# Contexts turned early, first self maxima inside qkv's last batches, and waits by quarter of the rows

### What does this kernel compute?

```python
# first block (L0)
xq  = ada_ln(x, cond, Wss_q)            # (1 + scale) * layernorm + shift
xkv = ada_ln(ctx, cond, Wss_kv)
x   = x + softmax(q(xq) @ k(xkv).T / sqrt(32)) @ v(xkv) @ Wp + bp      # 16 heads, 77 keys
# second block (L1)
shift_a, scale_a, gate_a, shift_m, scale_m, gate_m = split(silu(cond) @ W_mod + b_mod)
h = layernorm(x) * (1 + scale_a) + shift_a
x = x + gate_a * (self_attention(h @ W_qkv + b_qkv) @ W_proj + b_proj) # 16 heads, 512 keys
x = x + cross_attention(layernorm(x) @ W_qc, layernorm(ctx) @ W_kvc) @ W_cproj + b_cproj
h = layernorm(x) * (1 + scale_m) + shift_m
x = x + gate_m * (gelu(h @ W_mlp1 + b_mlp1) @ W_mlp2 + b_mlp2)
```

### What does the change do?

- The second context is normalised, turned and modulated beside the keys and values of the first, into buffers of its own; only its split into parts comes after the first values. The context rows are loaded and their statistics taken tile by tile.
- `product` can wait before each chunk; queries, qk products and the mlp's up products wait for the chunk of the layernorm's rows that they read, and the context's keys for the chunk of the context.
- In the context attention stages the layernorm's quarter comes first in a step at g == 0, the tiles of projection are (0, 0, 2, 2) over the four groups where they were (0, 1, 2, 1), and the last batch's residual rows have a buffer of their own, in the place of the first query stack.
- Self attention's fetches of its first stacks are issued in qkv's batch 4 (of 0 to 7) where they were in batch 6, and its first maxima are spread over batches 6 and 7.
- Key, diagonal and query tiles of both context attentions and the places of the mlp's weights move, and with them the waits for a place to come free.

```diff
@@ -288,6 +288,10 @@
     def ring(self, b):
         return self.rings[b >= self.first]
 
+    def chunk(self, pe, b):
+
+        return lambda c: pe.wait_ge(*self.lo(b * KC + c))
...
-def product(e, out_ap, pairs, at_once=3):
+def product(e, out_ap, pairs, chunk_ready=None, at_once=3):
+
 
     terms = three_products(pairs)
     for i, (l, r) in enumerate(terms):
+        if chunk_ready and i % 3 == 0:
+            chunk_ready(i // 3)
         mm = e.matmul(out_ap, l, r, start=i == 0, stop=i == len(terms) - 1)
         if i < len(terms) - 1 and i % at_once == at_once - 1:
             yield
...
-        self.xn = at("prepare_context_normed", [P, TT, D], s_at(16))
-        self.xT = at("prepare_context_turned", [P, KC, CT], s_at(80))
-        self.vst = [at(f"prepare_value_rows{i}", [P, D], s_at(80) + 4 * CT * KC + i * 2 * KB) for i in range(2)]
-        self.bv = [at(f"prepare_value_bias{l}", [P, D], o) for l, o in enumerate((s_at(80) + 4 * CT * KC + 4 * KB, A_AT + 30 * KB))]
+        self.xn = [at("prepare_context_normed", [P, TT, D], s_at(16)), self.xc]
+        self.xT = [at(f"prepare_context_turned{j}", [P, KC, CT], s_at(o)) for j, o in enumerate((80, 16))]
+        self.vst = [at(f"prepare_value_rows{i}", [P, D], s_at(26 + 2 * i)) for i in range(2)]
+        self.bv = [at(f"prepare_value_bias{l}", [P, D], o) for l, o in enumerate((s_at(30), A_AT + 30 * KB))]
...
-        yield from braid(s.context(0), after(2, splits(1, 0, G)), after(2, modulations(0)))
-        yield from braid(s.keys(0), splits(1, G, G), after(1, modulations(1)))
-        yield from braid(s.values(0), modulations(2, 3), some(10, following))
-        yield from braid(s.context(1), some(4, following))
-        yield from braid(some(9, following), splits(0, 0, 2 * G))
+        yield from braid(s.turn(0), after(1 + TT, s.parts(0)), after(2, splits(1, 0, G)), after(2, modulations(0)))
+        yield from braid(s.keys(0), splits(1, G, G), s.turn(1), after(1, modulations(1)))
+        yield from braid(s.values(0), modulations(2, 3), after(1, s.modulate()), some(10, following))
+        yield from braid(s.parts(1), some(13, following), after(4, splits(0, 0, 2 * G)))
         yield from s.keys(1)
-        yield from s.values(1)
+        yield from braid(some(1, following), s.values(1))
 
     def late(self, s):
...
-            dve.wait_ge(*self.ctx_loaded(1))
             for t in range(TT):
                 r = self.rows(t)
+                dve.wait_ge(*self.ctx_loaded(t))
                 e.bn_stats(self.stats[0:r, t, :], self.xc[0:r, t, :]).then_inc(self.s_stats.sem, 1)
             dve.wait_ge(*self.s_stats(TT - 1))
...
+        def modulate():
+            act.wait_ge(*self.mod_made(1))
+            act.wait_ge(*self.t_wide(4 * KC - 1))
+            for c in range(KC):
+                for b in range(B):
+                    e.activation(self.xT[1][:, c, b * S:(b + 1) * S], self.xT[1][:, c, b * S:(b + 1) * S], ACT.Identity,
+                                 bias=k.mod_col[:, 3, c, b:b + 1],
+                                 scale=k.mod_col[:, 2, c, b:b + 1]).then_inc(self.modulated.sem, 1)
+                yield
+
+        def parts(j):
+            xh, _ = self.parts
+            if j:
+                act.wait_ge(*self.vp(TT - 1))
+            for c in range(KC):
+                act.wait_ge(*(self.modulated(c * B + B - 1) if j else self.t_wide(2 * c + 1)))
+                e.copy(xh[:, c, :], self.xT[j][:, c, :]).then_inc(self.t_hi.sem, 1)
                 yield
 
...
+    def rows(self, b):
+
+        return self.k.x if b < B - 1 else self.last_rows
...
                 return None
             if g == 0:
                 turning[b] = s.turn(b)
-                return after(1, some(1, turning[b]))
+                return some(1, turning[b])
...
             if g == 1 and b > 0:
-                s.add_base(b - 1)
                 projecting = s.project(b - 1)
             if g > 0 and b > 0:
-                tiles = (0, 1, 2, 1)[g]
-                part = after(4 if g == 1 else 0, some(tiles * 4, projecting))
+                tiles = (0, 0, 2, 2)[g]
+                part = some(tiles * 4, projecting)
                 side += [part] * tiles
             if g == 0 and b > 0:
                 side.append(after(1, base(b - 1)))
...
-            yield from braid(s.attend(n), asking, asking if g >= 2 else None,
+            yield from braid(quarter(m) if m < LAST and g == 0 else None, s.attend(n), asking, asking if g >= 2 else None,
                              after(1, s.fetch(n + 3)) if n + 3 < LAST else None,
                              s.maxima(n + self.MAX) if n + self.MAX < LAST else None,
                              s.max_rows(n + self.ROWS) if n + self.ROWS < LAST else None,
-                             s.finish(n - 1) if n else None, quarter(m) if m < LAST else None, *side)
+                             s.finish(n - 1) if n else None, quarter(m) if m < LAST and g > 0 else None, *side)
             if g == 0 and b + 1 < B:
                 s.load_values(b + 1)
+            if g == 1 and b > 0:
+                s.add_base(b - 1)
+            if n == LAST - G:
+                s.load_base(B - 1)
         s.values(LAST - 1)
-        s.load_base(B - 1)
         yield from s.finish(LAST - 1)
         yield from some(self.tail, following)
         s.add_base(B - 1)
@@ -1083,20 +1107,22 @@
...
         def load_base(b):
-            if b > 0:
+            if b == 0:
+                for done in self.freed_bias + self.freed_x:
+                    sp.wait_ge(*done)
+                e.dma_start(self.bias_tile[:], self.bp.partition_broadcast(P)).then_inc(self.bias_loaded.sem, 16)
+            elif b < B - 1:
                 sp.wait_ge(*self.x_stored(b - 1))
             else:
-                for done in self.freed_x:
-                    sp.wait_ge(*done)
-            e.dma_start(k.x[:], self.x_in[b].rearrange("(t p) d -> p t d", p=P)).then_inc(self.x_loaded.sem, 16)
+                sp.wait_ge(*self.score((LAST - G) * GH + GH - 1))
+            e.dma_start(self.rows(b)[:], self.x_in[b].rearrange("(t p) d -> p t d", p=P)).then_inc(self.x_loaded.sem(b), 16)
 
...
-                if b == B - 1:
-                    weave(some(3, following))
+                if b >= B - 2:
+                    weave(some(b - B + 3, following))
                 yield
             for t in range(NT):
                 s.value(b, t)
                 next(turning, None)
-                if b == B - 1:
-                    weave(some(3, following))
+                if b >= B - 2 and (b < B - 1 or t < 2):
+                    weave(some(b - B + 3, following))
                 yield
             weave(turning)
-            if b == B - 2:
+            if b == B - 4:
                 next(following)
...
-                side.append(some((1, 5, 3, 6, 8)[n - LAST], following))
+                side.append(some((1, 5, 4, 12, 12)[n - LAST], following))
...
-        yield from some(12, following)
+        yield from some(5, following)
...
-                            {"w_q": 32, "q": (64, 72, 48, 56), "keys": (s_at(80), s_at(80) + 4928),
-                             "diagonals": (s_at(80) + 9856, s_at(80) + 19712), "v": 12, "p": 0, "w_p": 16})
+                            {"w_q": 32, "q": (48, 56, 64, 72), "keys": (s_at(80), s_at(80) + 4928),
+                             "diagonals": (s_at(80) + 19712, s_at(80) + 9856), "v": 12, "p": 0, "w_p": 16})
...
-                               {"w_q": 0, "q": (16, 24, 48, 56), "keys": (s_at(80) + 9856, s_at(96)),
-                                "diagonals": (s_at(80), s_at(96) + 4928), "v": 44, "p": 32, "w_p": 64})
+                               {"w_q": 0, "q": (80, 88, 48, 56), "keys": (s_at(16) + 9856, s_at(96)),
+                                "diagonals": (s_at(16), s_at(96) + 4928), "v": 44, "p": 32, "w_p": 64})
...
-        l0.add_projection_weights(prepare.vp(2 * TT - 1))
+        l0.add_projection_weights(prepare.t_lo(2 * KC - 1), prepare.v_added(2 * TT - 1), *prepare.all_stored(0)[1], *prepare.all_stored(1)[1])
         late_mods = prepare.mod_product(len(SOURCES) - 1)
-        qkv.add_weights(((late_mods, l0.smax(tiles)), (l0.q_product(last),), (l0_score(last - 2),)))
+        qkv.add_weights(((late_mods, l0.smax(tiles)), (l0.q_product(last),), (l0_score(last),)))
...
-        cross.set_freed(parts=(qkv.v_product(tiles - NT),), q=((self_score(last - 2),),) * 2 + ((self_score(last),),) * 2,
-                        keys=((self_score(last - 1),), (attention.projected(tiles),)),
-                        diagonals=((self_score(last - 1),), (attention.projected(tiles),)),
+        cross.set_freed(parts=(qkv.v_product(tiles - NT),), q=((self_score(last - 1),),) * 2 + ((self_score(last),),) * 2,
+                        keys=((self_score(last - 2),), (attention.projected(tiles),)),
+                        diagonals=((self_score(last - 2),), (attention.projected(tiles),)),
```

(55 more changed lines are left out.)

42 lines of the change are left out of this document (20 added, 22 removed).

### Where does the old version spend its time?

One profiled execution on the slowest core, in us unless ns is written; L12 is line 12 of the kernel. 1 busy time (PEld: TensorE's weight loads), 2 busy tenths in 40 slices (PEclk: granted clock), 3 DMA queues, 4 the chain that ended last, 5 costly groups with the idle time before them and its releaser, 6 DMA issues. The chain is left out here.

```text
span 2658.4 us, 32309 instructions
## 1 busy us (share of the span) xinstructions
PE 2434.8 (92%) x12048; PEld 1696.6 (64%) x12048; DVE 1381.1 (52%) x2463; ACT 1027.0 (39%) x1831; POOL 586.4 (22%) x325
## 2 busy tenths in 40 slices
PE   6678999889998889999998789999989999999998
PEld 5556666568886344444444356666578888888887
DVE  4456655554445777767778456666643222222221
ACT  2535444333331445555555334343433322332231
POOL 2001211210000356666665411211010011001100
PEclk9889998999998899999999889999999999999999
DMA  6477767555556455555553367777442001101110
GB/s 227 133 181 212 226 178 211 158 174 186 182 182 175 116 121 139 144 132 120 132 129 99 120 174 208 189 189 198 148 142 68 26 30 56 56 19 38 56 40 16
DMA packets 261227, 354.19 MB, mean 133 GB/s; under 512 B 60931, under 2 KB 109147, under 8 KB 261070
## 3 DMA queue, kind: packets, MB, share of 16 engines
q1 hardware_dynamic: 259902, 348.27, 45.9%
q0 software_dynamic: 1168, 3.85, 0.4%
HBM read 233.78 MB, written 116.69 MB: 132 GB/s over the span
## 5 line engine op out<-in xcount | busy, mean ns | idle before, releaser
L1786 DVE TENSOR_REDUCE negated_max<-banks 128x1 f32<-128x512 f32 x512 | 331.0, 675 | 146.4 <-PE banks L1851 146.1
L1950 ACT ACTIVATE self_exponentials<-banks 128x512 f32<-128x512 f32 x512 | 286.2, 594 | 281.4 <-PE banks L1872 131.3
L1752 POOL TENSOR_TENSOR self_exponentials<-self_exponentials,self_exponentials 128x2048 f32<-128x2048 f32 x64 | 302.5, 4726 | 228.0 <-ACT self_exponentials L1950 228.0
L2151 PE MATMUL banks<-mlp_w_down_hi,out_parts 128*128 128x512 f32 x1024 | 333.8, 389 | 0.1
L2107 DVE TENSOR_TENSOR out_parts<-wide,out_parts 128x512 fp32r<-128x512 f32 x128 | 93.0, 727 | 378.8 <-ACT out_parts L2180 378.8
L1872 PE MATMUL banks<-self_query_stack,self_key_stack 98*128 98x512 f32 x512 | 236.4, 463 | 32.1 <-ACT self_exponentials L1950 25.5
L2170 ACT ACTIVATE wide<-banks,bias_columns 128x512 f32<-128x512 f32 x128 | 88.3, 690 | 427.9 <-PE banks L389 427.8
L1872 PEld LDWEIGHTS banks<-self_query_stack,self_key_stack 98*128 98x128 f32 x512 | 98.2, 192 | 223.1 <-ACT self_exponentials L1950 178.1
L1851 PE MATMUL banks<-self_key_stack,self_query_stack 96*128 96x512 f32 x512 | 208.1, 413 | 13.0 <-DMA self_key_stack<-k_parts_self 7.9
L2151 PEld LDWEIGHTS banks<-mlp_w_down_hi,out_parts 128*128 128x128 f32 x1024 | 192.2, 188 | 40.5 <-DVE x_rows L1233 0.5
L333 POOL TENSOR_SCALAR norm_rstd<-norm_mean_var 128x4 f32<-128x4 f32 x32 | 8.8, 274 | 909.7 <-DVE norm_mean_var L312 909.1
(11 more groups left out here) (201 smaller groups left out, 5347.9 us busy)
## 6 DMA issues: line engine op xcount, KB each, us to landing
L_query_stack<-q_parts_L SPq DMA_DIRECT2D x96, 256.0 KB, 4.6
x<-x_rows SPq DMA_DIRECT2D x24, 1024.0 KB, 4.9
norm_x<-x SPq DMA_DIRECT2D x24, 1024.0 KB, 7.6
self_query_stack<-q_parts_self SPq DMA_DIRECT2D x96, 256.0 KB, 4.0
self_key_stack<-k_parts_self SPq DMA_DIRECT2D x96, 256.0 KB, 6.3
x_rows<-x SPq DMA_DIRECT2D x24, 1024.0 KB, 6.1
cross_query_stack<-q_parts_cross SPq DMA_DIRECT2D x96, 256.0 KB, 4.8
q_parts_L<-out_parts SPq DMA_DIRECT2D x32, 512.0 KB, 3.8
```

What stands on the lines that cost most here:

```text
L1752: e.tensor_tensor(self.p[kt - 1][:], self.p[kt - 1][:], self.p[kt][:], ALU.add).then_inc(self.paired.sem, 1)
L1786: e.tensor_reduce(k.nm[n % 2][:, h * NT + t:h * NT + t + 1], k.bank[:, self.max_banks.of["max", i], :], AX_X, ALU.max, negate=True).then_i ...
L1950: e.activation(self.p[kt][:, h, :], k.bank[:, self.scores.of["score", i], :], ACT.Exp, scale=SCALE).then_inc(self.exp.sem, 1)
L2151: mm = e.matmul(bank, l, w, start=j == 0 and q == 0, stop=j == JC - 1 and q == 2)
```

### What were the times without the change?

| | us |
|---|---|
| time, median of 3 | 2665.46 (2660.66 to 2665.61) |
| the profiled execution's own time | 2660.24 |
| its span | 2658.4 |
| TensorE (PE) busy | 2434.8 (92%) |
| VectorE (DVE) busy | 1381.1 (52%) |
| ScalarE (ACT) busy | 1027.0 (39%) |
| GpSimd (POOL) busy | 586.4 (22%) |

### What was expected?

TensorE was taken to bound the kernel, busy 2434.8 of 2658.4 us, so only idle time and clock could change. Terms of 10, 7, 3, 7 and 3 us sum to 30, taking 2665.5 to 2636 us, range 2606 to 2662.

### Did it help?

Faster: a run takes 3.1% less time than it did.

The changed kernel took 2582.2 us (median of 4, 2574.7 to 2585.7) against 2665.5 us: a ratio of 0.9686 with a 95% interval of 0.9661 to 0.9711, 83 us faster. The profiled execution took 2574.66 us with a span of 2572.9 us and is the lowest of the four; the two spans differ by 85.5 us. TensorE's busy time fell from 2434.8 to 2401.8 us and its idle time from 223.6 to 171.1 us: 33.0 + 52.5 = 85.5. The number of its matmuls is the same, 12048.

A forecast was written before the change was run, and what follows sets the result against it.

The forecast's parts named there:

- priced at 3 + 7 + 3 us: x_rows and layernorm waits shrink: 3 us at 500 to 600, 7 us at 1450 to 1600, 3 us before the last stage.
- Nothing was counted for the clock: Granted clock, 0.87 to 0.91 at the stage handovers: no gain from it was included in the 30 us.
- 10 us in the preparation: First 200 us: preparing the second context beside the first keys and values, with quarter waits, saves 10 of 62.8 us idle.
- 7 us from self attention's earlier fetches and maxima: Before self attention: stacks fetched two qkv batches earlier, maxima one earlier, take 7 us of the 7.9 us key stack wait.
- the slower side: Early maxima and fetches in qkv delay copies and stores: 1.4 us in each of 36 products, about 2686 us; slower 0.13.
- Waits by quarter: Preparation: products wait for one quarter of their operand at a time, shortening the chain; included in its 10 us.

### Why was the prediction wrong in size and place?

The prediction was 2636 us with a range from 2606 to 2662; the kernel took 2582.2 us. The direction was right, and the gain of 83 us was nearly three times the 30 us forecast.

**The main cause** is three moves of work inside the step of the two context attention stages: the projection of the batch before in groups 2 and 3 instead of 1 to 3, the bias additions of its residual rows behind group 1 in GpSimd's stream instead of ahead of it, and the layernorm first in a step. Made on the kernel before and nothing else with them, they took it from 2661.3 us to 2618.2 us, ratio 0.9838 (0.9800 to 0.9876), 43 of the 81 to 83 us that the whole change is worth. Taken out of the changed kernel, tiles and additions together cost 38 us (2620.5 us), and the layernorm's place 10 us (2591.9 us).

- *The later projections, the layernorm first in a step, the last rows' own buffer and the new places of keys and diagonals, priced at 3 + 7 + 3 us.* This is the step that failed. 13 us were given to three handovers. Take the body of a context attention stage as the time up to the start of its last query product and its end as the time from there to its last projection. Measured, the bodies and ends of the two stages shortened by 58.6 us (13.2 + 10.9 + 23.7 + 10.8), and the handover from self to cross attention, given 7 us, by 2.4; some 5 us of the bodies' share are matmuls that moved into the ends and that handover. The waits of TensorE for the residual rows (x_rows) and for the layernorm's rows were read where they are longest, at the handovers. But 11.0 of the 23.0 us for x_rows recurred from batch to batch inside the two stages, five times 1.6 to 1.9 us in cross attention and five times 0.4 to 0.7 us in L0, in stretches that were given no term at all.
- *What the table of waits did not name.* The 9.3 us wait for the layernorm's rows at the end of L0 was in the table of waits, but its releaser, VectorE, had itself waited 11.88 us for GpSimd, which stood at bias additions of another batch. Following the releaser one engine further shows it. With the additions alone put back into the changed kernel, the ends of the two context stages grew by 9.1 and 10.1 us and the kernel took 2596.2 us, 14 us more.
- *The two parts hold each other.* The additions moved alone made the kernel before slower, 2684.7 us against 2662.7, since a tile of projection in group 1 then waited for them (waits for x_rows 41.1 us in place of 23.0). Moved with the tiles they gain. A price for this move by itself has even the wrong sign here.
- *Nothing was counted for the clock.* 33.0 of the 85.5 us by which the spans differ are busy time of TensorE over the same 12048 matmuls; its mean granted clock rose from 0.959 to 0.972, and busy time times granted clock is 2335 us in both. Part of it is luck of the profiled execution, the fastest of four: two variants of the changed kernel with the same time (one with every product waiting for all its rows, one with self attention's first fetches and maxima back in qkv's last two batches) were profiled at 0.969, with 2405.4 and 2409.4 us of busy time, 25 to 29 us below the kernel before. A wait can be paid once as idle time and again in the matmuls after it, as long as the granted clock is low: with the additions alone moved in the kernel before, the body of cross attention lost 6.6 us as idle time and 13.5 us as longer busy time, that of L0 13.7 and 7.3 us. The Trainium skill, "TensorE: Matmul & The Clock Gate", section "What's actually happening", says that the clock is gated between two levels, 1.2 and 2.4 GHz, by how busy the array has been; the trace of the kernel before agrees, by these two stretches of it (no matmul in the first, a granted clock of 0.50 in the second, which is 1.2 GHz). A matmul of the same shape takes 0.39 us ahead of the idle time and 0.63 us behind it:

```profile
1568.00:1572.00 4.00, 0.00 (x0) 0.00 (x0) 0.94 (x2) 0.61 (x1) 0.00 (x0) 0.89 1.04 389
1572.00:1576.00 4.00, 3.81 (x10) 3.25 (x11) 4.00 (x10) 0.00 (x0) 0.00 (x0) 0.50 0.92 215
```

```profile
1567.27 0.39 PE L389 MATMUL banks<-x_lo,cross_w_q_hi 128*128 128x512 f32 x1
...
1573.97 0.63 PE L389 MATMUL banks<-x_lo,cross_w_q_hi 128*128 128x512 f32 x1
```

- *10 us in the preparation.* Right in kind, but half of what was measured: 21.3 us. The direct waits of TensorE there for the context's parts and normalised rows were 9.1 and 7.9 us before and 0.7 and 6.0 us after. The wait of 10.1 us for L0's first key diagonals is gone as well. GpSimd cleared their tiles at 131.7 us only, after waiting 23.4 us for the stores of the context values out of the same place, and the first of them at 98.6 us in the changed kernel, with no wait ahead of it. This is read from the two traces; no run put the preparation back. The wait in the kernel before:

```profile
PE banks L389 <- DMA L_key_diagonals<-k_parts_ctx: 10.1, 1, 10.1
```

- *7 us from self attention's earlier fetches and maxima.* The wait of 7.9 us did go, but the stretch from the last L0 projection to qkv's last value product took 285.6 us against 286.5. Eighteen loads of stacks and one of values, issued within 9.6 us ahead of qkv's stores, brought a wait of 15.1 us. The mechanism is one that the prediction named for the slower side, early fetches that hold back the stores of a batch; it struck once instead of in each of 36 products. With those fetches and maxima put back the kernel took 2579.8 us, the same.
- *Waits by quarter.* They were credited within the preparation. With every product waiting for all four quarters again, the changed kernel took 2582.1 us, so they gave nothing that can be measured.

**What stays open.** With tiles and additions put back the changed kernel is 24 us slower than with the additions alone put back, so that is what the tiles of projection are worth in it. TensorE's idle time accounts for half, and its direct waits name it: in the L0 body it idled 22.4 against 16.7 us (3.5 us more for banks that ScalarE has to empty of the layernorm's turned rows, 1.9 us for x_rows), in the body of cross attention 19.9 against 13.2 us (5.3 us for x_rows, 1.4 us more for the layernorm's low parts). The other half is busy time, 9.6 and 3.5 us, with 9 more matmuls in each body; in the L0 body the granted clock was 0.93 against 0.95. Why TensorE comes to wait for ScalarE there, and why the layernorm's place is worth 10 us, was not isolated.

The change's gain beyond the three moves is about 40 us. By the traces the preparation's 21 us are half of it. The last rows' buffer gave 2 us in the medians; the quarter waits and the earlier fetches and maxima gave nothing measurable. The new places of keys, diagonals and weights were not run by themselves, and no run says where the remaining 17 us or so come from.

### What carries over to other kernels?

Where engines run hand-interleaved in-order streams, follow a wait through its releaser to what that engine itself waited for: a small operation can stand behind another batch's work that waits for a load. Move such work together with its consumer: moved alone, the additions made the kernel 22 us slower; moved with the projection and the layernorm, they made it 43 us faster. Price a wait that recurs in every batch by the time from batch to batch and not by its own length, because the clock's share comes on top: the first tile of projection in cross attention came every 47.1 to 48.9 us before, and every 44.7 us both in the changed kernel and with the three moves alone, where the wait itself had been 1.6 to 1.9 us. And expect early loads ahead of another stage's stores to cost about what they save: here 15.1 us of wait came for 7.9 us that went, and the time was the same. Fewer loads at a time were not tried.

### What did the runs show of the hardware?

- Longer waits in each batch cost TensorE busy time besides idle time, by an amount that varies: 6.6 us more idle and 13.5 us more busy in the body of cross attention (344.7 us long, granted clock 0.93 instead of 0.97), 13.7 and 7.3 us in the body of L0 (353.7 us, 0.93 instead of 0.94).
- One issue of a store on SyncE took 0.37 us elsewhere in qkv. Behind 18 loads of 256 KB and one of values, issued within 9.6 us, the next four issues took 3.56, 2.07, 3.22 and 2.04 us, and ScalarE waited 18.37 us for a store's end.
